# Reordered front, norm copy moved to GpSimd and more output adds on VectorE in a language-model tower

## What was changed

Four groups of edits are made together.

- Front: the Gram products and variances run ahead of the product that makes the qkv matrix, or in the middle of it; the variances of batches 1 and 2 and their powers on GpSimd move earlier. The six loads of the first half of k go out from ScalarE's queue rather than the sync queue. The stacks of the unscaled rows (`low_stack(low, ...)`, their transposes and copies) and the copy of the down scales move from ahead of the heads into head units 0 and 1.
- Second norm: the pass that writes `xs`, scaled and shifted, goes from ScalarE to GpSimd, which applies `(h + nmean) * rs` in one instruction; the small product `nmr2` is gone.
- The loops over the tiles of the second norm are unrolled in full.
- End: 14 rather than 8 of the 32 output adds run on VectorE, four of them among the first 16, and the last four all on VectorE.

```diff
 
-        def tiles(eng, slot, head, lag):
-            turns = (NT - head) // TB
-            for s in range(head):
-                slot(s, s, 0)
-            with eng.Fori(0, turns) as i:
-                for r in range(head, head + TB):
-                    slot(i * TB + r, r, i)
-            for s in range(head + turns * TB, NT + lag):
+        def tiles(slot, lag):
+            for s in range(NT + lag):
                 slot(s, s, 0)
...
         def dve_tile(x):
-            return x >= 16 and x % 2 == 1
+            if x < 16:
+                return x % 4 == 3
+            return x % 2 == 1 or x >= 28
 
...
             return sum(dve_tile(y) for y in range(x))
+        def load_stack(eng, i, h0, h1, signal):
+            b, x = i // 2, i % 2
+            eng.wait_ge(qk_out[i % 2], 16 * (b + 1))
+            dst = (qT, kT)[x][:, b * H + h0:b * H + h1, :]
+            for r, j in enumerate(((0, 0, 0, 1, 1, 2), (0, 1, 2, 0, 1, 0))[x]):
+                eng.dma_start(dst[r * E:(r + 1) * E], qkd[b, x, j].rearrange("(h e) s -> e h s", h=H)[:, h0:h1, :])\
+                    .then_inc(signal, 16)
 
...
 
-            def load_stack(i, h0, h1, signal):
-                b, x = i // 2, i % 2
-                sp.wait_ge(qk_out[i % 2], 16 * (b + 1))
-                dst = (qT, kT)[x][:, b * H + h0:b * H + h1, :]
-                for r, j in enumerate(((0, 0, 0, 1, 1, 2), (0, 1, 2, 0, 1, 0))[x]):
-                    sp.dma_start(dst[r * E:(r + 1) * E], qkd[b, x, j].rearrange("(h e) s -> e h s", h=H)[:, h0:h1, :])\
-                        .then_inc(signal, 16)
             store_parts(0)
             store_parts(1)
+            load_stack(sp, 0, 0, 4, qk_in[0])
             for i in range(2):
-                load_stack(i, 0, 4, qk_in[0])
-            for i in range(2):
-                load_stack(i, 4, 8, qk_in0b)
+                load_stack(sp, i, 4, 8, qk_in0b)
             store_parts(2)
...
             for i in range(2, 4):
-                load_stack(i, 0, H, qk_in[1])
+                load_stack(sp, i, 0, H, qk_in[1])
             for b in range(2, NB):
...
             pool.wait_ge(ids_in, 16)
-            gather(0, 10)
+            gather(0, 8)
             rstd1(0)
-            gather(10, 14)
+            gather(8, NT)
             rstd1(1)
-            gather(14, NT)
+            rstd1(2)
             low_part(2)
             low_part(3)
-            rstd1(2)
             rstd1(3)
...
                         .then_inc(rstd2_made, 1)
+                    n = i * TB + (r - 2)
+                    if r >= 4:
+                        pool.wait_ge(xsT_ps, s * 2 - 6)
                     pool.wait_ge(rstd2_made, s - 1)
-                    pool.tensor_tensor(nmr2[:, t:t + 1], nmean2[:, t:t + 1], rs2[:, t:t + 1], ALU.mult)\
-                        .then_inc(shift2_made, 1)
+                    pool.wait_ge(h_made, s - 1)
+                    stand(pool)
+                    pool.tensor_scalar(xs[:, r % 2, :], hres[:, n, :], nmean2[:, t:t + 1], rs2[:, t:t + 1],
+                                       ALU.add, ALU.mult).then_inc(xs_made, 1)
 
...
             copy_lowT(2)
+            load_stack(act, 1, 0, 4, qk_in[0])
             copy_stack(1, lowTs, S, S, 6)
...
             copy_stack(3, lowTs, 3 * S, S, 6)
-            copy_stack(4, lowTs0, 0, 2 * S, 4)
-            copy_stack(5, lowTs0, 2 * S, 2 * S, 5)
-            act.wait_ge(dsT_ps, 1)
-            act.wait_ge(spow_step, 9)
-            act.activation(tab[:, :, 2 * KD:3 * KD].rearrange("p t h -> p h t"),
-                           bank(3)[:, 0:KD * IT].rearrange("p (h t) -> p h t", h=KD), ACT.Copy,
-                           scale=spow[:, 7:8].bitcast(F32)).then_inc(dtab_made, 1)
 
...
                     high(4 + u // 3 * 2 + u % 3, 7)
+                if u == 0:
+                    act.wait_ge(dsT_ps, 1)
+                    act.wait_ge(spow_step, 9)
+                    act.activation(tab[:, :, 2 * KD:3 * KD].rearrange("p t h -> p h t"),
+                                   bank(5)[:, 0:KD * IT].rearrange("p (h t) -> p h t", h=KD), ACT.Copy,
+                                   scale=spow[:, 7:8].bitcast(F32)).then_inc(dtab_made, 1)
+                    copy_stack(4, lowTs0, 0, 2 * S, 4)
+                elif u == 1:
+                    copy_stack(5, lowTs0, 2 * S, 2 * S, 5)
 
...
                                    bank(2 + 2 * ((r - 1) % 2), 2), ACT.Copy).then_inc(h_made, 1)
-                if tile_live(r, 2):
-                    t, n = (r - 2) % TB, i * TB + (r - 2)
-                    if r >= 4:
-                        act.wait_ge(xsT_ps, s * 2 - 6)
-                    act.wait_ge(shift2_made, s - 1)
-                    act.wait_ge(h_made, s - 1)
-                    stand(act)
-                    act.activation(xs[:, r % 2, :], hres[:, n, :], ACT.Identity, scale=rs2[:, t:t + 1],
-                                   bias=nmr2[:, t:t + 1]).then_inc(xs_made, 1)
-            tiles(act, norm_slot, 5, 4)
+            tiles(norm_slot, 4)
             schedule(act, slot)
...
             def values(b, k):
+                if b == 0:
+                    dve.wait_ge(Bs_in, 16 * TERMS)
                 dve.wait_ge(qkv_ps, b * 3 + 3)
...
             var1(0)
+            dve.wait_ge(sall_in, 32)
+            dve.memset(smax[:, :], 0.0).then_inc(smax_made, 1)
+            dve.wait_ge(smax_made, 1)
+            for m in range(2):
+                x = dve.tensor_reduce(smax[:, m:m + 1], gs[:, :, m, :], AX.XY, ALU.max, apply_absolute_value=True)
+            x.then_inc(smax_made, 1)
+            scaled_stack(0)
             split_M()
-            dve.wait_ge(smaxT_ps, 1)
-            dve.reduce_max(smax[0:2, 2:3], bank(3)[0:2, 256:256 + P], AX.X).then_inc(smaxT_step, 1)
-            dve.wait_ge(smaxT_step, 1)
-            dve.tensor_copy(smaxT[:, :], smax[0:2, 2:3].broadcast_to([2, P])).then_inc(smaxT_step, 1)
-            scaled_stack(0)
-            var1(1)
-            dve.wait_ge(Bs_in, 16 * TERMS)
             residue(0, 2)
...
             values(0, 0)
+            var1(1)
+            dve.wait_ge(smaxT_ps, 1)
+            dve.reduce_max(smax[0:2, 2:3], bank(3)[0:2, 256:256 + P], AX.X).then_inc(smaxT_step, 1)
+            dve.wait_ge(smaxT_step, 1)
+            dve.tensor_copy(smaxT[:, :], smax[0:2, 2:3].broadcast_to([2, P])).then_inc(smaxT_step, 1)
             scaled_stack(1)
+            var1(2)
             dve.wait_ge(sall_ps, 1)
...
 
-            var1(2)
             residue(2, 2)
...
             scaled_stack(3)
-            for f in range(2):
-                dve.wait_ge(lstackT_ps, 2 * f + 2)
-                low_stack(low[:, :, :], f * 2 * TB, 2 * TB)
 
...
                             .then_inc(max_made, 1)
+                if u < 2:
+                    dve.wait_ge(lstackT_ps, 2 * u + 2)
+                    low_stack(low[:, :, :], u * 2 * TB, 2 * TB)
                 if u < 4:
...
                         down_add(s - 1, r - 1, q)
+                    if r == CELLS + 1:
+                        out_add(q)
                 for q in range(14):
...
                         down_add(s, r, q)
+                    if r == CELLS:
+                        out_add(q)
                     if r == CELLS + 1 and q < KD:
...
             def out_add(x):
-                if x == 17:
-                    dve.wait_ge(hkeep_in, 16 * NT)
                 if dve_tile(x):
+                    if dve_tiles(x) == 0:
+                        dve.wait_ge(hkeep_in, 16 * NT)
                     t, j = tail_tile(x)
...
             i.then_inc(M_ps, 1)
+            transpose_low(0)
             pe.wait_ge(wqkv_in, 16)
...
                 if k == KD // 2:
-                    transpose_low(0)
+                    pe.wait_ge(M_made, 1)
+                    gram(0)
                 i = pe.matmul(bank(7)[0:KS, 0:MC], Bc[:, k, :, :], wqkv[:, k, :], start=(k == 0), stop=(k == KD - 1))
             i.then_inc(qkv_M_ps, 1)
-            pe.wait_ge(M_made, 1)
-            gram(0)
-            pe.wait_ge(sall_in, 32)
-            for k in range(KD):
-                i = pe.transpose(bank(3)[:, k * IT:(k + 1) * IT], ds_ld[:, k * P:(k + 1) * P], identf[0:IT, 0:IT])
-            i.then_inc(dsT_ps, 1)
-            pe.wait_ge(smax_made, 2)
-            pe.transpose(bank(3)[0:2, 256:256 + P], smax[:, 0:2], identf[:, :]).then_inc(smaxT_ps, 1)
 
...
             transpose_low(1)
-            gram(1)
-            pe.wait_ge(smaxT_step, 2)
-            pe.matmul(bank(3)[:, 256 + P:258 + P], smaxT[:, :], identf[0:2, 0:2], start=True, stop=True)\
-                .then_inc(sall_ps, 1)
             pe.wait_ge(lstack_ones, 1)
             transpose_stack(0, 0, TB, 6)
+            gram(1)
             pe.wait_ge(lowTs_made, 1)
...
             project(0, 2, 0)
+            pe.wait_ge(smax_made, 2)
+            pe.transpose(bank(3)[0:2, 256:256 + P], smax[:, 0:2], identf[:, :]).then_inc(smaxT_ps, 1)
             transpose_low(2)
+            gram(2)
+            pe.wait_ge(smaxT_step, 2)
```

(32 more changed lines are left out.)

## What the kernel has to compute

```python
low = A.T[x]                                   # x: (4, 512) ids, A: (16, 50257)
h = einsum('bsr,dr->bsd', low, B) * 2          # B: (1024, 16)
n = layernorm(h)                               # eps 1e-5, no weights
qk = (n @ Wqk.T + bqk)                         # 8 heads, 16 wide
v = n @ Wv.T + bv
a = softmax(q @ k.T) / sqrt(128)
h = h + (a @ v) @ Wo.T + bo
n = layernorm(h)
Wg, Wu, Wd = dequantized int4, one scale per 128 inputs    # 3584 wide
h = h + (silu(n @ Wg.T) * (n @ Wu.T)) @ Wd.T
```

## The kernel as it stood

| what | value |
|---|---|
| median of 3 runs | 1464.92 us (1462.63 to 1465.28) |
| the profiled execution | 1464.16 us, span 1462.2 us, mean granted clock of TensorE 0.97 |
| busy, share of the span: PE, DVE, ACT, POOL | 95%, 67%, 75%, 26% |
| first scores of the heads (L1187) on PE | 50.63 us |
| 24 loads of q and k parts in a row on the sync queue (L395) | from 30.25 us, 12.02 us to issue |
| second norm, one tile to the next in the steady part | about 4.05 us |
| first and last output add on POOL (L589) | start 1427.35 us, end 1455.7 us |
| an output add on POOL (L589), on DVE (L1074) | 1.24 us, 0.69 us |

### Profiler output for the unedited kernel

The page is one execution under the profiler, slowest core; times in us unless marked ns, Lnnn a source line. Parts: engine busy times, 40 slices in busy tenths (PEclk is TensorE's granted clock), DMA queues, the critical chain, the costliest instruction groups (busy, mean ns, idle before and its releaser), DMA issues.

```text
span 1462.2 us, 20821 instructions
## 1 busy us (share of the span) xinstructions
PE 1391.8 (95%) x6571; PEld 631.5 (43%) x6571; DVE 973.3 (67%) x1456; ACT 1098.8 (75%) x1197; POOL 373.0 (26%) x493
## 2 busy tenths in 40 slices
PE   5698888899999999999999999999999999999997
PEld 3233244344444444444444444444444444444445
DVE  6677557166676667666766677666766676667766
ACT  2477858777877787778777877787777877787773
POOL 6311011121222122212222222212221222122218
PEclk7589999899999999999999999999999999999998
DMA  4570023201110111111100111011101111112136
GB/s 119 118 132 1 1 87 130 87 30 44 43 44 14 43 43 43 34 38 43 43 30 28 43 43 43 29 43 43 43 14 43 43 43 32 40 43 79 80 115 231
DMA packets 35826, 82.02 MB, mean 56 GB/s; under 512 B 6018, under 2 KB 16579, under 8 KB 35792
## 3 DMA queue, kind: packets, MB, share of 16 engines
q1 hardware_dynamic: 35280, 81.45, 17.8%
q0 software_dynamic: 512, 0.13, 0.1%
HBM read 61.37 MB, written 19.92 MB: 56 GB/s over the span
## 4 chain that ended last, share of the span: by engine, by line
PE 87%; ACT 6%; POOL 3%; DVE 2%; issue 2%; DMA 0%; ACTq 0%; POOLq 0%; SPq 0%; DVEq 0%
PE banks L1337 26%; PE banks L1338 26%; PE banks L1324 26%; PE banks L1217 2%; PE banks L1198 2%; PE banks L1187 1%; ACT sums L723 1%; PE banks L1280 1%; POOL wreg L589 1%; ACT xT L668 1%; ACT hres L713 1%; POOL xT L589 1%; ACT hres L665 1%; PE banks L1229 1%; POOL sums L589 1%
## 5 line engine op out<-in xcount | busy, mean ns | idle before, releaser
L1038 DVE SCALAR_TENSOR_TENSOR hres<-banks,cur,hres 128x512 f32<-128x512 f32 x864 | 630.6, 748 | 320.8 <-PE banks L1324 319.7
L1337 PE MATMUL banks<-xT,wreg 128*128 128x512 f16 x1792 | 680.9, 380 | 3.7 <-DVE xT L992 1.4
L1338 PE MATMUL banks<-xT,wreg 128*128 128x512 f16 x1792 | 680.6, 380 | 0.0
L683 ACT ACTIVATE banks<-banks,cur 128x1024 f32<-128x1024 f32 x392 | 426.6, 1088 | 160.0 <-PE banks L1338 159.4
L1324 PE MATMUL banks<-zT,wreg 128*128 128x512 f16 x1792 | 533.8, 380 | 0.0
L686 ACT ACTIVATE banks<-banks,cur 128x1024 f32<-128x1024 f32 x392 | 426.6, 1088 | 80.0 <-PE banks L1338 79.6
L1337 PEld LDWEIGHTS banks<-xT,wreg 128*128 128x128 f16 x1792 | 175.2, 98 | 228.5 <-DVE sums L1054 9.9
L1324 PEld LDWEIGHTS banks<-zT,wreg 128*128 128x128 f16 x1792 | 175.5, 98 | 206.5
L1338 PEld LDWEIGHTS banks<-xT,wreg 128*128 128x128 f16 x1792 | 175.6, 98 | 205.8 <-issue 1.5
L537 POOL CAST zT<-sums 128x512 f16<-128x512 f32 x112 | 68.5, 612 | 723.7 <-DVE sums L1054 723.7
L539 POOL TENSOR_TENSOR zT<-sums,zT 128x512 f16<-128x512 f32 x112 | 129.7, 1158 | 9.0
(11 more groups left out here) (151 smaller groups left out, 618.9 us busy)
## 6 DMA issues: line engine op xcount, KB each, us to landing
qst<-gu_q SPq DMA_DIRECT2D x56, 512.0 KB, 3.3
qst<-dn_q SPq DMA_DIRECT2D x28, 512.0 KB, 4.5
hkeep<-hres SPq DMA_DIRECT2D x16, 512.0 KB, 2.6
xT<-qkd SPq DMA_DIRECT2D x36, 128.0 KB, 5.7
xT<-hkeep SPq DMA_DIRECT2D x8, 512.0 KB, 7.5
out<-xT SPq DMA_DIRECT2D x16, 256.0 KB, 3.2
qkd<-hres SPq DMA_DIRECT2D x8, 384.0 KB, 3.0
wreg<-hkeep SPq DMA_DIRECT2D x5, 512.0 KB, 7.0
```

Source lines behind the costliest of these rows:

```text
L683: act.activation(bank(0, 2), bank(0, 2), ACT.Copy, scale=cur[:, a, k:k + 1])\
L1038: dve.scalar_tensor_tensor(out=av, in0=ps, scalar=sc, in1=av, op0=ALU.mult, op1=ALU.add)\
L1337: pe.matmul(bank(2 * m + h), w, xT[:, 2 * p + h, k, 0, :], start=(k == 0), stop=False, skip_group_check=k > 0)
L1338: pe.matmul(bank(2 * m + h), w, xT[:, 2 * p + h, k, 1, :], start=False, stop=True, skip_group_check=k > 0)\
```

## Forecast, written ahead of the run

The feed-forward cells, about 1,180 us, were taken as TensorE-bound and untouched. Savings of 7 (second norm) + 2.5 (front) + 1.3 (end) = 10.8 us took 1464.9 to 1454 us, range 1448 to 1460.

## Measured

Faster: a run takes 1.3% less time than it did.

| | before | after |
|---|---|---|
| median | 1464.76 us (4 runs, 1462.63 to 1465.28) | 1445.23 us (4 runs, 1444.16 to 1445.92) |
| ratio | | 0.987, 95% interval 0.9857 to 0.9884 |
| span of the profiled execution | 1462.2 us | 1443.7 us |

A forecast was written before the change was run, and what follows sets the result against it.

The forecast's parts named there:

- the second norm: Second norm's tile loop: period falls from 4.05 to about 3.6 us, 16 x 0.45, so 7 us less, loop turns included.
- the size of TensorE's work: Second norm: TensorE has about 3.6 us of work per tile, against about 2.5 for ScalarE without xs and 3.3 for VectorE.
- ScalarE's queue is the tight one: Second norm: TensorE's transposes wait for ScalarE's 1.13 us xs pass; without it ScalarE has about 2.5 us per tile.
- the strongest way to be slower: GpSimd's pass and VectorE's work delay each other, 4.5 us a tile; front and end give nothing: 1472 us; slower given 0.05.
- The front: Ahead of the heads and in units 0 and 1: net 2.5 us less.
- The start of the heads: Taking the unscaled stacks, their copies and the scale copy out starts the heads about 4.5 us earlier.
- the return: Head units 0 and 1: some 2 us come back, as VectorE makes the stacks where its maxima are on the path.
- The loss of 3 us: Before the heads: six loads on ScalarE's queue, 0.5 us each, hold up its copy of stack 1 by about 3 us.
- an earlier power: Before the heads: a power no longer waiting behind GpSimd's 2.26 us of low parts makes up most of the loads' delay.
- The end: Last 30 us, set by GpSimd's 24 adds of 1.24 us; eighteen take 22.3 us; only 1 to 1.5 us less, 1.3 summed.
- VectorE becomes the limit: Last output adds: VectorE's 24 down adds and 14 output adds take 27 to 29.5 us, against 28.4 us GpSimd needs before.
- VectorE's down adds: Last 30 us: 24 down adds on VectorE at 0.75 to 0.85 us each.

## Afterwards

### Why the prediction was wrong

**The direction was right, the size and part of the mechanism were not.** 10.8 us less were forecast, 19.5 us less were measured (ratio 0.987, interval 0.9857 to 0.9884).

**Main cause: the second norm.** The prediction gave 7 us for it, with its loops unrolled and the pass that writes xs (the normalized tile) moved from ScalarE to GpSimd. These two edits alone took the kernel from 1463.29 us to 1446.09 us, 17.2 us less. Unrolling alone took it to 1460.96 us, so the move of the pass is worth 14.9 us by the medians. In the profiles of the whole change the stretch fell by 14.6 us, from 74.19 to 59.59 us. Two steps failed.

The first is the size of TensorE's work, the term that set the forecast period. I took 3.6 us a tile from the lengths of its matmuls in the timeline, where one f32 pair has 1.02 us and the eight transposes have 1.09 us. Those lengths overlap with the next matmul's. In the chain of waits they are 0.86 and 0.87 us, and the period after is 3.15 or 3.23 us. So a tile in the steady part came 0.82 us sooner or more, where 0.45 us was forecast; over 16 tiles that is an estimated 16 x 0.37 = 5.9 us of the miss. Another term was not in my sum at all: before, the last two tiles' transposes (256.47 and 260.25 us) ran at a granted clock of 0.50, TensorE's lower level of 1.2 GHz, behind idle times of 2.78 and 1.81 us in which TensorE waited for xs. They took 1.98 us each rather than 1.10 us, 1.8 us together. In the profile after, the last tile's took 1.09 us; with a spare pass on ScalarE the last tile's took 1.97 us again, so this part is not sure in every execution. The Trainium skill (Trainium Kernel Development and Optimization, Performance Expectations) calls matmul busy time "a bad metric for how close a kernel is to roofline, because matmuls are pipelined"; this case's trace shows that pipelining, with 1.09 us beside 0.87 us for the same eight transposes.

The second is the mechanism. I said that ScalarE's queue is the tight one, and that the gain is the work taken out of it. It was not: with a pass of 1.07 us put back into ScalarE's queue at the old place, whose result nobody reads, the kernel took 1442.20 us (1463.56 us before the change, measured beside it), no more than the 1445.23 us without the pass, with ScalarE busy 9.8 us of 10. What cost the time was a round trip. ScalarE wrote xs, TensorE transposed it, and ScalarE stood idle for about 0.75 us until it could copy the first half out, before it could turn to the next tile's h and xs. With the xs pass left on ScalarE and only its transposes, and the copies behind them, made one slot later, the kernel took 1450.99 us against 1460.96 us without that shift, and a tile 3.23 us rather than 3.87 us. GpSimd does the same by being another engine: in the steady part its pass is ready before TensorE asks, and no engine waits for its own result.

**GpSimd and VectorE did not hold each other up.** That was named as the strongest way to be slower, at 4.5 us a tile. GpSimd's pass takes 1.19 to 1.20 us, and VectorE's statistics take 1.29 to 1.31 us for two both before and after, its low parts 0.64 to 0.70 us. The Trainium skill (SBUF — State Buffer, section "SBUF: two separate sides") says that VectorE contends with GpSimd in a two-port mode, or with two inputs in SBUF against a GpSimd instruction that reads SBUF; these VectorE operations each read a bank of PSUM, and the trace agrees.

**The front: 2.5 us less forecast, nothing measured.** The front alone took 1463.56 us against 1463.29 us, ratio 1.000 (0.999 to 1.001). The start of the heads was about right (3.9 us sooner, 4.5 us forecast); the return, put at 2 us, was under-sized. The lead of 3.9 us was gone when VectorE took the first maximum of the third head unit, unit 2 (60.16 us, 59.58 us before), and at the end of the heads 0.6 us of it was left, 3.4 us given back. In units 0 and 1 VectorE makes each stack of the unscaled rows after its maxima, and TensorE, in program order, stands before the stack's transposes and so before the next unit's scores; both are in the chain of waits, 1.1 us of transposes each. Whether the stacks in a later unit would keep the gain was not tried. The loss of 3 us that I charged to the six loads on ScalarE's queue, and set mostly against an earlier power, did not stand by itself either: with the loads back on the sync queue the front took 1463.21 us, the same, because the second stack waits for a power on GpSimd that now follows eight gathers.

**The end: 1.3 us less forecast, 3.4 us measured.** The new deal of output adds alone took 1459.86 us against 1463.29 us. That VectorE becomes the limit was right; three sizes were not. GpSimd's 24 adds before filled 29.6 us (1427.35 to 1456.93 us) and not 28.4 us, which left the last one out; 24 x 1.24 us would have said 29.8 us. VectorE's down adds were mis-sized: I took up to 0.85 us each from a merged row of six in 5.09 us, in which VectorE was idle for some 0.6 us. In a row with nothing to wait for, four took 2.96 us and two 1.40 us, 0.70 to 0.74 us each, so that 23 of them and 14 output adds at 0.6 us fill 25.9 us (1412.97 to 1438.89 us) rather than 27 to 29.5 us. And this run of VectorE's starts 5.9 us after the last cell's tanh, where GpSimd's adds started 7.3 us after it.

### What to carry to other kernels

When an engine has an idle gap in each turn of a steady loop, follow the chain through one full turn and ask whether it comes back to the same engine; a round trip is broken by one more stage of lag as well as by another engine. Take a pipelined engine's cost from starts to starts (or from the chain), never from the lengths of single rows, and look for waits inside a merged row before dividing it. Work moved from ahead of a pipeline into its first turns is free only if the engines that it is given to have slack there; TensorE's program order makes a transpose that waits for VectorE hold up the next scores.

### What the runs showed of the hardware that was not expected

- In front of the transposes at the end of the kernel TensorE is idle for 2.38 us. Behind it the granted clock fell to 0.50 (1.2 GHz) for some 3 us in four of the nine profiles and stayed at 1.00 (2.4 GHz) in the five others, with the same idle time in all nine. Where VectorE was the limit of the end, that stretch took 33.49 us with the fall (one profile) and 31.80 us without it (two profiles).
- The fourth gather of the front landed at 10.84 us in one profile and at 12.80 us in another, and the start of the heads shifted by 2.2 us with it. The two gather instructions before it took 0.94 and 1.03 us on GpSimd in the first and 1.43 and 1.55 us in the second; what makes them longer no run shows.
- GpSimd's f32 pass of 128x1024 with two per-row operands took 1.19 us, no longer than ScalarE's 1.25 us for the same shape.
